# A fused transformer block on one core: two of eight chunks of the shared experts run behind the routed experts, beside the combination

## The diff under test

The shared stage takes six chunks (6, 7, 0, 1, 2, 3) instead of eight; chunks 4 and 5 are computed in a new last stage, `stage_rest`, together with the combination. For that, the shared weights `sgu` and `sd`, the down biases, the shares and the first turned chunk stay on chip through the routed experts, whose row, part and output buffers get memory of their own. The 16 routed experts are spread over six chunks, two or three experts (four or six halves) in each. Small tables of the routing lie for a time in the room of the last two experts' weights, so the first of their halves waits until the slots are made. The parts of the first two blocks are loaded in the experts' stage, which no longer loads `mid_rows`, clears the retired semaphores on GpSimd ahead of its gathers, and no longer waits at its end for the last scatters. `stage_rest` loads all 16 tiles of `mid_rows`, then all results, each into room of its own, and stores from SyncE's queue.

```diff
+EARLY = [CH - 2, CH - 1] + list(range(CH - 4))
+LATE = [CH - 4, CH - 3]
+CN = len(EARLY)
+FIRST_E = [i * E_N // CN for i in range(CN + 1)]
...
+        spare = W[:, E_N - 2:E_N, :, :, :].rearrange("p e h c f -> p (e h c f)").bitcast(F32)
+        taken = [0]
+        def early(width, dt=F32):
+            taken[0] += width
+            a = spare[:, taken[0] - width:taken[0]]
+            return a if dt is F32 else a.bitcast(dt)
+        best = early(NT * 8).rearrange("p (t n) -> p t n", t=NT)
...
-            for i in range(CH):
-                if i == CH - 2:
+            for i in range(CN):
+                if i == CN - 2:
                     sp.wait_ge(scattered, 16 * 2 * NT)
                     sp.dma_start(table[:, :, :], table_dram.rearrange("(j p) w -> j p w", p=BLK)).then_inc(table_loaded, 16)
                 for s in range(ST):
...
                 for s in range(ST):
                     if i >= 2:
                         load_x(i - 1, s)
-                for n in range(RAW_N + max(i * PER - 1, 0), min((i + 1) * PER - 1 + RAW_N, 2 * E_N)):
+                for n in range(RAW_N + (2 * FIRST_E[i - 1] + 3 if i else 0), min(RAW_N + 2 * FIRST_E[i] + 3, 2 * E_N)):
                     load_raw(n)
             for s in range(ST):
-                store_x(CH - 2, s)
-            sp.wait_ge(gu_psum, CH * SH_N)
+                load_x(CN - 1, s)
             for s in range(ST):
-                load_x(CH - 1, s)
-            sp.wait_ge(token_ready, 1)
-            for j in range(2):
-                e = sp.value_load(expert[0:1, j:j + 1], min_val=0, max_val=E_N - 1)
-                sp.dma_start(e_parts[j], expert_down_parts(k)[bass.ds(e, 1), :, :].rearrange("o p n -> (o p) n")).then_inc(parts_loaded[j], 16)
+                store_x(CN - 2, s)
+            sp.wait_ge(gu_psum, (CN - 1) * SH_N)
+            sp.dma_start(xT[0][:, :, :, :].rearrange("p s h d -> p s (h d)"), turned_dram[LATE[0], :, :, :]).then_inc(late_loaded, 16)
...
+            for i in range(1, CN):
+                if i == CN - 1:
                     block_tables()
                 gate(i, 0)
                 if i > 1:
-                    up_lows(2 * i - 1)
+                    for e in experts_of(i - 1)[1:]:
+                        up_lows(e)
                 low_part(i, 0)
                 add_sums(i - 1)
                 gate(i, 1)
-                up_lows(2 * i)
+                up_lows(FIRST_E[i])
...
+                act.activation(sharesT[0:K_ROWS, 0:NT // 2, :], turned_shares(0)[0:K_ROWS, :, :], ACT.Copy).then_inc(shares_ready, 1)
+                act.activation(late_shares[0:K_ROWS, :, :], turned_shares(1)[0:K_ROWS, 0:2 * ST, :], ACT.Copy).then_inc(shares_ready, 1)
+                act.activation(sharesT[0:K_ROWS, NT // 2:, :], turned_shares(1)[0:K_ROWS, 2 * ST:, :], ACT.Copy).then_inc(shares_ready, 1)
...
+                if n == 2 * (E_N - 2):
+                    act.wait_ge(slots_ready, 1)
                 act.activation(W_half(n, 0), raw[n % RAW_N][:, :, :], ACT.Copy).then_inc(raw_high, 1)
...
+                halves = range(2 * FIRST_E[i], 2 * FIRST_E[i + 1])
+                quarter = lambda n: halves[len(halves) * n // 4:len(halves) * (n + 1) // 4]
...
+        parts = [a[:, :] for a in two("e_parts", [P, 2 * F2 * D], BF16)]
...
+            k.clear_retired(pool)
...
-            for i in range(2):
-                pool.wait_ge(stored[i], 16 * ((NBLK + 1 - i) // 2))
...
+            for j in range(NBLK):
+                e = sp.value_load(expert[0:1, j:j + 1], min_val=0, max_val=E_N - 1)
+                if j >= 2:
+                    sp.wait_ge(d_psum, j - 1)
+                sp.dma_start(parts[j % 2], expert_down_parts(k)[bass.ds(e, 1), :, :].rearrange("o p n -> (o p) n")).then_inc(parts_loaded[j % 2], 16)
             for i in range(2):
-                sp.wait_ge(x_stored[i], 16 * CH)
-            for j in range(2, NBLK):
-                e = sp.value_load(expert[0:1, j:j + 1], min_val=0, max_val=E_N - 1)
-                sp.wait_ge(d_psum, j - 1)
-                sp.dma_start(parts[j % 2], expert_down_parts(k)[bass.ds(e, 1), :, :].rearrange("o p n -> (o p) n")).then_inc(parts_loaded[j % 2], 16)
-                if 8 <= j < 8 + NT:
-                    sp.dma_start(mid[:, j - 8, :], mid_dram[j - 8, :, :]).then_inc(mid_loaded, 16)
+                sp.wait_ge(x_stored[i], 16 * CN)
...
+def stage_rest(k, out, sgu, sd, down_bias, shares, xT, late_loaded, stored):
 
     nc = k.nc
     with ExitStack() as ctx:
         sb = lambda name, shape, dt: ctx.enter_context(nc.sbuf_tensor(name, shape, dt))
-        SLOTS = 6
-        got = [sb(f"m_got{i}", [P, 2, D], F32) for i in range(SLOTS)]
+        two = lambda name, shape, dt: [sb(f"{name}{i}", shape, dt) for i in range(2)]
+        x = sb("m_x", [P, NT, D], F32)
+        got = sb("m_got", [P, NT, 2, D], F32)
+        gf = two("m_gf", [P, F2, CHUNK], F32)
+        y_hi, y_lo = (sb(f"m_{n}", [P, SH_N, F2, CHUNK], BF16) for n in ("yhi", "ylo"))
+        xT = [xT, sb("m_xT", [P, ST, 2, DC * P], BF16)]
+        psG = [ctx.enter_context(nc.psum_tensor(f"ps_mg{i}", [P, F2, CHUNK], F32)) for i in range(2)]
+        psU = [ctx.enter_context(nc.psum_tensor(f"ps_mu{i}", [P, F2, CHUNK], F32)) for i in range(2)]
+        psD = [ctx.enter_context(nc.psum_tensor(f"ps_md{i}", [P, D], F32)) for i in range(ST)]
         sem = lambda name: k.semaphore(("m_" + name))
-        first_added, done, stored = sem("fa"), sem("do"), sem("st")
-        loaded = [sem(f"l{i}") for i in range(SLOTS)]
+        gu_psum, gelu_done, y_full, y_high, y_low, d_psum, first_added, shared_added, done, out_stored, xT_loaded = (
+            sem(n) for n in ("gu", "ge", "yf", "yh", "yl", "dp", "fa", "sa", "do", "st", "xt"))
+        x_loaded, got_loaded = sem("x"), [sem(f"g{i}") for i in range(NT)]
         block = ctx.enter_context(nc.Block())
         out_dram = out.rearrange("b s d -> (b s) d")
         results = k.scratch["results"][0:2 * TOK, :].rearrange("(s t p) d -> t p s d", s=2, p=P)
+        mid_dram = k.scratch["mid"].rearrange("(t p) d -> t p d", p=P)
+        TILES = [c * ST + s for c in range(CH) if c not in LATE for s in range(ST)] + [c * ST + s for c in LATE for s in range(ST)]
+        LN_ = len(LATE)
 
         @block.sync
         def _(sp):
-            for t in range(NT):
-                b = t % SLOTS
-                if t >= SLOTS:
-                    sp.wait_ge(done, t - SLOTS + 1)
-                sp.dma_start(got[b][:, :, :], results[t, :, :, :]).then_inc(loaded[b], 16)
+            sp.dma_start(xT[1][:, :, :, :].rearrange("p s h d -> p s (h d)"),
+                         k.scratch["turned"].rearrange("(i s) p d -> i p s d", s=ST)[LATE[1], :, :, :]).then_inc(xT_loaded, 16)
+            for t in TILES:
+                sp.dma_start(x[:, t, :], mid_dram[t, :, :]).then_inc(x_loaded, 16)
+            for i in range(2):
+                sp.wait_ge(stored[i], 16 * ((NBLK + 1 - i) // 2))
+            for n, t in enumerate(TILES):
+                sp.dma_start(got[:, t, :, :], results[t, :, :, :]).then_inc(got_loaded[n], 16)
+            for n, t in enumerate(TILES):
+                sp.wait_ge(done, n + 1)
+                sp.dma_start(out_dram[t * P:(t + 1) * P, :], x[:, t, :]).then_inc(out_stored, 16)
+            sp.wait_ge(out_stored, 16 * NT)
 
         @block.vector
         def _(dve):
+            def hidden(i, e):
+                dve.wait_ge(gelu_done, i * SH_N + (e + 1))
+                for f in range(F2):
+                    last = dve.scalar_tensor_tensor(gf[e][:, f, :], psU[e][:, f, :],
+                                                    k.vectors[:, ROWS["sb1"] + 2 * e + f:ROWS["sb1"] + 2 * e + f + 1],
+                                                    gf[e][:, f, :], ALU.add, ALU.mult)
+                last.then_inc(y_full, 1)
+                dve.wait_ge(y_high, i * SH_N + (e + 1))
+                dve.tensor_tensor(y_lo[:, e, :, :], gf[e][:, :, :], y_hi[:, e, :, :], ALU.subtract).then_inc(y_low, 1)
+            def add_shared(i):
+                for s in range(ST):
+                    t = LATE[i] * ST + s
+                    dve.wait_ge(d_psum, i * ST + s + 1)
+                    dve.tensor_tensor(x[:, t, :], x[:, t, :], psD[s][:, :], ALU.add).then_inc(shared_added, 1)
+            def add_results(n):
+                t = TILES[n]
+                if n >= NT - LN_ * ST:
+                    dve.wait_ge(shared_added, n - (NT - LN_ * ST) + 1)
+                dve.wait_ge(got_loaded[n], 16)
+                dve.tensor_tensor(x[:, t, :], x[:, t, :], got[:, t, 0, :], ALU.add).then_inc(first_added, 1)
+                dve.wait_ge(first_added, n + 1)
+                dve.tensor_tensor(x[:, t, :], x[:, t, :], got[:, t, 1, :], ALU.add).then_inc(done, 1)
+            hidden(0, 0)
+            hidden(0, 1)
             dve.wait_ge(x_loaded, 16 * NT)
-            for t in range(NT):
-                b = t % SLOTS
-                dve.wait_ge(loaded[b], 16 * (t // SLOTS + 1))
```

(126 more changed lines are left out.)

57 lines of the change are left out of this document (22 added, 35 removed).

## The program it belongs to

```python
aff = jax.nn.sigmoid(jnp.einsum('bsd,de->bse', x, wa))
topk_p, topk_i = jax.lax.top_k(aff, K)                      # K = 2 of E = 16
topk_p = topk_p / jnp.sum(topk_p, axis=-1, keepdims=True)
combine = jnp.sum(jax.nn.one_hot(topk_i, E, dtype=x.dtype) * topk_p[..., None], axis=2)
routed = jnp.einsum('bsed,bse->bsd', _experts_all(x, rg, rgb, rw1, rb1, rw2, rb2), combine)
shared = jnp.sum(_experts_all(x, sg, sgb, sw1, sb1, sw2, sb2), axis=2)      # SH = 2 experts
return x + shared + routed
# an expert: w2( gelu(x @ g + gb) * (x @ w1 + b1) ) + b2, width 256 inside
```

## The kernel as it stood

| what | us |
|---|---|
| median of 3 runs (lowest, highest) | 1315.07 (1304.37, 1317.45) |
| profiled execution: its own time / span | 1321.37 / 1319.6 |
| shared stage, first and last matmul of it | 897.6 to 1049.4 |
| TensorE busy in the stretch 895 to 1052 | 137.5 of 157 |
| ScalarE waits for `s_raw` loads in the stretch 895 to 1060 | 36.7 (gate) + 11.7 (up) |
| SyncE's load of `s_x` that begins the third round | 946.7 |
| last half of the routed weights taken by ScalarE | 1044.4 |
| TensorE busy in the stretch 1080 to 1265, routed experts | 185.0 of 185 |
| combination, first load of results to the end of the span | 1283.3 to 1319.6 |

### Profiler output for the unedited kernel

How to read it: one execution, slowest core, us unless ns; L and a number is a source line. 1 busy time by engine, 2 the same in 40 slices (tenths; PEclk the granted TensorE clock), 3 DMA queues, 4 the chain that set the end, 5 groups by cost and what they waited for, 6 DMA issues and landing times. The chain is left out here.

```text
span 1319.6 us, 25710 instructions
## 1 busy us (share of the span) xinstructions
PE 1101.8 (83%) x9691; PEld 816.9 (62%) x9691; DVE 908.2 (69%) x1657; ACT 716.9 (54%) x1087; POOL 595.9 (45%) x572
## 2 busy tenths in 40 slices
PE   4899996269998499857899999698988799999950
PEld 4677776234544266626777776497666488888840
DVE  6389998858887577557788878488734545555526
ACT  4465764248887255436877776394433335454520
POOL 1344443124545122225777778312763235555520
PEclk9899998779999799867999998758999989999985
DMA  7583420003233402221222220194667648876749
GB/s 259 166 253 120 159 70 40 0 33 128 95 128 112 152 16 102 75 89 33 49 50 51 57 55 12 53 381 147 194 181 221 221 144 270 301 269 241 238 148 359
DMA packets 79151, 187.12 MB, mean 142 GB/s; under 512 B 10288, under 2 KB 12486, under 8 KB 78140
## 3 DMA queue, kind: packets, MB, share of 16 engines
q1 hardware_dynamic: 59900, 136.77, 31.4%
q0 software_dynamic: 8544, 24.68, 6.1%
q10 hardware_dynamic: 10592, 24.12, 5.8%
HBM read 131.11 MB, written 48.14 MB: 136 GB/s over the span
## 5 line engine op out<-in xcount | busy, mean ns | idle before, releaser
L377 PE MATMUL ps_y<-kv,toep 128*128 128x288 f32 x640 | 158.9, 411 | 6.9 <-DMA toep<-taps_padded 6.9
L377 PEld LDWEIGHTS ps_y<-kv,toep 128*128 128x128 f32 x640 | 122.6, 192 | 42.9 <-DMA toep<-taps_padded 8.9
L1390 POOL TENSOR_TENSOR at_pl<-at_pf,at_ph 128x1024 bf16<-128x1024 f32 x64 | 136.5, 2133 | 2.7 <-ACT at_ph L1447 2.7
L361 POOL TENSOR_TENSOR kv<-kx 128x1024 f32<-128x1024 f32 x32 | 60.6, 1894 | 89.4 <-PE ps_y L377 38.6
L2277 POOL DMA_INDIRECT expert_results<-sgu,target x47 | 70.3, 1495 | 55.3 <-ACT sgu L2309 55.3
L1443 ACT ACTIVATE at_pf<-ps_st 128x1024 f32<-128x1024 f32 x64 | 65.4, 1022 | 53.9 <-PE ps_st L1579 51.2
L1497 DVE TENSOR_REDUCE at_negmax<-ps_s 128x4 f32<-128x1024 f32 x64 | 78.3, 1224 | 2.8 <-PE ps_s L1540 0.9
L895 PEld LDWEIGHTS ps_eg<-e_xT,e_w 128*128 128x128 bf16 x1128 | 68.8, 100 | 14.3 <-DVE e_w L2350 1.9
L895 PE MATMUL ps_eg<-e_xT,e_w 128*128 128x128 bf16 x1128 | 72.8, 222 | 3.4 <-DVE e_xT L2357 3.4
L835 PE MATMUL ps_fH<-w1T,f_qaT 128*128 128x512 bf16 x256 | 65.4, 414 | 9.1 <-ACT f_h L743 8.4
L895 PE MATMUL ps_eu<-e_xT,e_w 128*128 128x128 bf16 x1128 | 72.6, 222 | 0.0
(11 more groups left out here) (389 smaller groups left out, 3197.0 us busy)
## 6 DMA issues: line engine op xcount, KB each, us to landing
sgu<-down_parts SPq DMA_DIRECT2D x47, 512.0 KB, 5.1
w_raw<-in_L_ffn_w ACTq DMA_DIRECT2D x32, 512.0 KB, 4.4
toep<-taps_padded SPq DMA_DIRECT2D x32, 256.0 KB, 3.4
f_draw<-in_L_ffn_rw SPq DMA_DIRECT2D x16, 512.0 KB, 4.2
down_parts<-f_dparts SPq DMA_DIRECT2D x16, 512.0 KB, 2.9
s_raw<-in_L_ffn_rg SPq DMA_DIRECT2D x16, 512.0 KB, 5.6
s_raw<-in_L_ffn_rw SPq DMA_DIRECT2D x16, 512.0 KB, 6.3
m_got<-expert_results SPq DMA_DIRECT2D x16, 512.0 KB, 10.1
```

Of the source, the lines that this page charges most:

```text
L361: pool.tensor_tensor(pairs[:, :, :, 0:HD0], x[:, :, 0:HD0].unsqueeze(2).broadcast_to([P, ROWS_N, WIDE, HD0]), partners(x, 0, 1, WIDE), ALU ...
L377: last = pe.matmul(y[:, l * B:(l + 1) * B, :, WIDE - 1:], toep[h % 2][:, (DC - 1 - l + m) * P:(DC - l + m) * P], kv[h % 2][:, m * B:(m + 1 ...
L1390: pool.tensor_tensor(pl[u % 4][:, :, :, :], pf[u % 2][:, :, :, :], ph[u % 4][:, :, :, :], ALU.subtract)\
```

## Measured

New time over old: 1.0091, so slower.

The changed kernel took 1327.75 us (median) against 1315.07 us before; the ratio is 1.0091 with a 95% interval of 1.0055 to 1.0126, so it is slower by about 12 us, 0.9%. Ratios leave out single executions that ran slower than the rest of their kernel; here one of 13 took 6073 us. The profiled execution of the changed kernel took 1327.89 us, with a span of 1325.9 us.

The account below looks back on a forecast made before the run. The prediction took SyncE's in-order queue of weight halves to bound the shared stage and DMA bytes plus a tail of sums the last stage; -11 + 8 + 1 = -2 and a little more gave 1312 us, range 1297 to 1328.

Parts of the forecast that it names:

- 11 us won in the shared stage: Shared stage: with two chunks fewer it gives 7 to 15 us, likeliest 11, not TensorE's 32.
- 8 us lost in the last stage: Tail behind the experts: it gets longer by 8 us, as x, turned input and late chunks join.
- 1 us for clearing semaphores: Experts' stage: clearing semaphores before the third gather adds perhaps 1 us.
- a little won because loads leave the experts: Routed experts: x loads that leave them give a little more, with no size of its own.
- behind the DMA: Last stage: the last late chunk's 32 us of TensorE were said to fit behind the loads and stores.
- one tail of eight sums: Last stage: eight tiles, 1.4 us of VectorE each, wait behind the last late chunk.
- begin 6 us earlier: Start of the last stage: its loads were to start about 6 us earlier, at 1277 instead of 1283.3.
- the prediction's byte count: Last stage: 16.5 MB to move, or about 49 us, against 36 us before.
- a round of six halves: SyncE's queue in the shared stage: two more halves cost about 5 us, so a round takes 24 to 25 us.
- the last half land at 1038 instead of 1044: Shared stage: three rounds of six and one of four, about 94 us from 946.7, end near 1038.
- the queue's wait for the stored tile alone: SyncE's queue in the shared stage: x's load waits for x's store to land, and the next weight halves stand behind it.
- a slower end of 1330 us: Whole kernel: rounds stretch to 28 us, shared stage gives nothing, tail costs 14; slower by over 1% had chance 0.20.

## Looking back

### Why the prediction of about no change was wrong

The prediction was 1312 us, 3 us below the kernel before, from four terms: 11 us won in the shared stage, 8 us lost in the last stage, 1 us for clearing semaphores, and a little won because loads leave the experts. The kernel went to 1327.75 us, about 12 us up. Of the 16 us between forecast and result, 10 come from the shared stage and 6.6 from the last one; the small terms nearly cancel.

**The main cause.** The last stage grew from 36.3 to 52.8 us, 16.5 us, and the shared stage, which no longer computes two chunks worth 32 us of TensorE, gave back about 1 us (155.9 us before, 155.0 as the mean of four traces of its changed code, which lie between 150.0 and 158.0). With 1.9 us won in the passage to the last stage and 0.5 in the experts the sum is about 13 us, against a measured loss of 12.

**The last stage: forecast +8, measured +14.6 with the earlier start counted in.** One step that failed is the one that put the 32 us of TensorE "behind the DMA" and let the bytes and one tail of eight sums set the end. With all 4 MB of loads of x left out of that stage it took 52.7 us, so those bytes do not set its end. With the late chunks left out instead it took 47.8 us. The chain is TensorE's first three up passes and first down products (1273.2 to 1297.3), then VectorE, almost gapless to 1323.2. The work fits in TensorE's time, but VectorE's fixed order put the low part of the second chunk, which had to wait for the first chunk's down products, ahead of 15 tiles of sums whose data had begun to land at 1290. A second pair of tiles for the hidden parts and sums in between won 3.1 us of the 5.0.

The other step is the start. The stage was to begin 6 us earlier, a term for which no row was given. It began 8.8 us behind the start of the last scatter where it had begun 10.7 behind, so 1.9 us earlier, and the same 8.8 us stand in all seven traces with the new stage. What fills them is not known.

**The bytes were nearly right, and second.** Without the late chunks the stage took 47.8 us, with the DMA full from 1283 to 1313, where the prediction's byte count gave about 49. So two limits stand close together: 47.8 us by the bytes and 52.8 by the chain. The late work cost 5.0 us; the 11.5 us between 36.3 and 47.8 are about what 4.7 MB more weigh at 390 GB/s, 12 us (an estimate). They do not add up: the bytes of x, taken away alone, gave 0.1 us. The Trainium skill, "DMA: Bandwidth & Descriptors", section "Where 436 GB/s comes from", has transfers between HBM and SBUF bound at about 358 GB/s for a core, half of what two cores share, and the fabric at 435. Here one core works alone: the stretch 1283 to 1293 of the changed kernel, in which it only loads, shows 390 GB/s, and 1293 to 1313 of the kernel before, in which it loads and stores at once, 407; the measurement decides.

**The shared stage: forecast 7 to 15 us, measured about 1.** That TensorE's 32 us would not come back was right. The failed step is the pace of the queue that brings in the weight halves, in two ways.

First the sizes. The prediction had a round of six halves take 24 to 25 us, 5 us for the two halves more; those that end in a load waiting for a store took 26.7 to 29.9 us in four traces. The queue sent out the last 22 halves in 89.7 us before and in 86.9 to 92.4 after: its pace did not change. And the working has the last half land at 1038 instead of 1044, 6 us earlier, while 946.7 plus its own 94 us is 1040.7; no row carries the rest of the 11 us. Counted from the load that begins the third round, ScalarE took the last half 97.7 us later before and 95.0 after (mean of four), and the way from there to the experts' first transpose grew from 9.1 us to 10.2 to 11.0.

Then the mechanism. Which wait holds the round was read too simply, as the queue's wait for the stored tile alone. With the residual in two pairs of tiles, so that no load waits for a store, the rounds did not shrink (27.7 and 28.7 us) and the stage took 150.5 us. With the low parts of the weights written earlier by VectorE it took 148.3 us. With both it took 140.7 us, and the kernel's ratio fell from 1.0091 to 0.9981 (0.9920 to 1.0042). Two waits stand side by side: the store of x, and a buffer of the ring of three that VectorE frees only behind the next chunk's gate, the product of its hidden values. Both together are worth 14 us against the mean of the four traces. What sets the 140.7 us is in part open: a wait of the same kind is left in each round.

**The clock.** The prediction left it out. In the shared stage the granted clock was 0.96 before and 0.83 to 0.86 in four traces after, as TensorE's idle time grew (from 18.5 to 37.5 us in the trace of the change), so that 32 us of work less were 22 to 26 us of busy time less. In the last stage the first 24 matmuls took 5.28 us, with a granted clock of 0.72 over the first ten us, and later ones 2.78 at 1.00, so 2.5 us more stand at the head of the chain. The Trainium skill, "TensorE: Matmul & The Clock Gate", Part 1, says that the engine falls to half of its clock when idle; here it had stood still for 9.8 us before those matmuls, and the trace agrees.

**Clearing semaphores: forecast 1 us, measured none.** GpSimd was held: its first gather came 8.7 us behind the experts' first transpose instead of 1.3. But TensorE's second set of transposes came at 8.8 us, against 9.1 before.

**The other side.** The prediction named a slower end of 1330 us, with rounds of 28 us, nothing won in the shared stage and a last stage 14 us longer. That is nearly what happened; it stood there only as the far end, and its rounds of 28 us were right for another reason than the one given, since the store's wait alone did not hold them.

### What to carry to other kernels

Work that is moved behind another engine's idle time must fit that stage's chain, not just its engine's free time: follow who waits for whom in the new place, in each engine's fixed order, and let no ready work queue behind a wait. Taking work off an engine gives time only if that engine sets the pace. Here the pace was that of 32 weight halves through a ring of three buffers, and it stayed what it was with 32 us less on TensorE. Where undoing one wait gives little, look in the timeline for the wait that takes its place before giving up the reading. And work every term of a sum out to its end from rows: 11 us were entered where the working gave 6 at most, and 6 us of an earlier start where 1.9 came.

### What the runs showed of the hardware

The part of the program ahead of the shared stage, which the change leaves alone, ended between 883.6 and 897.5 us in eight traces, and the unchanged code of the shared stage took 150.0 to 158.0 us in four. A difference of a few us in one stage can't be read from a pair of traces. The last stage's length, by contrast, lay between 51.3 and 52.8 us in the five traces in which its chain was the same, four of them within 0.2 us.
